# Attention's projections in halves between its transposes, and the transposes of context and normed rows one pair ahead

**Profiler page.** How to read it: one execution, slowest core, us unless ns; L and a number is a source line. 1 busy time by engine, 2 the same in 40 slices (tenths; PEclk the granted TensorE clock), 3 DMA queues, 4 the chain that set the end, 5 groups by cost and what they waited for, 6 DMA issues and landing times.

```text
span 700.5 us, 14869 instructions
## 1 busy us (share of the span) xinstructions
PE 636.0 (91%) x4276; PEld 528.5 (75%) x4277; DVE 483.9 (69%) x1077; ACT 301.0 (43%) x685; POOL 347.9 (50%) x404
## 2 busy tenths in 40 slices
PE   8889899899898868689999999999999999999994
PEld 7768777778686656578887878878788788787873
DVE  6656676667874648877676667667667667667796
ACT  5445554555554242135444444444444344344331
POOL 3870010010122428896767767767897498000574
PEclk9989999999999597899999999999999999999997
DMA  9956325145501111444526426426454533010354
GB/s 288 400 221 256 125 102 223 48 178 211 212 31 46 68 50 44 170 144 172 172 85 211 157 98 210 153 95 216 130 198 137 165 133 107 30 37 22 91 146 133
DMA packets 48178, 100.07 MB, mean 143 GB/s; under 512 B 4624, under 2 KB 23824, under 8 KB 48144
## 3 DMA queue, kind: packets, MB, share of 16 engines
q0 software_dynamic: 11120, 48.24, 20.8%
q1 hardware_dynamic: 36320, 51.06, 20.5%
q10 hardware_dynamic: 704, 0.33, 0.2%
HBM read 58.19 MB, written 39.19 MB: 139 GB/s over the span
## 4 chain that ended last, share of the span: by engine, by line
PE 75%; DVE 11%; ACT 5%; issue 5%; DMA 2%; POOL 1%; SPq 0%; DVEq 0%; ACTq 0%; POOLq 0%
PE ps_s L657 29%; PE ps_o L704 9%; PE ps_o L708 5%; PE ps_t L557 5%; PE ps_o L569 4%; PE ps_s L545 4%; PE ps_t L671 3%; PE ps_t L484 3%; PE ps_x L484 3%; ACT probT L832 2%; DVE x_all L1403 2%; PE ps_s L540 2%; PE ps_x L679 1%; PE ps_s L671 1%; DVE ag L1313 1%
## 5 line engine op out<-in xcount | busy, mean ns | idle before, releaser
L657 PE MATMUL ps_s<-ring,xTh 128*128 (+1 forms) x644 | 192.2, 421 | 0.6 <-DVE xTl L1327 0.5
L657 PEld LDWEIGHTS ps_s<-ring,xTh 128*128 128x128 f32 x644 | 111.6, 192 | 18.2 <-issue 1.0
L1313 DVE TENSOR_TENSOR ag<-ps_s,up_bias 128x512 f32<-128x512 f32 x145 | 99.9, 689 | 12.0 <-PE ps_s L657 7.6
L657 PE MATMUL ps_s<-ring,xTl 128*128 (+1 forms) x322 | 101.2, 396 | 0.0
L1437 POOL TENSOR_TENSOR ring<-stage,ring 128x512 fp32r<-128x512 f32 x80 | 100.5, 1288 | 1.2
L704 PE MATMUL ps_o<-ring,hTh 128*128 x258 | 95.8, 409 | 1.1 <-DVE hTl L1322 1.0
L1425 POOL TENSOR_TENSOR ve<-mv,eps 128x2 f32<-128x2 f32 x16 | 4.0, 247 | 181.6 <-DVE mv L1122 142.2
L708 PE MATMUL ps_o<-ring,hTl 128*128 (+1 forms) x322 | 91.6, 284 | 0.0
L899 ACT ACTIVATE ps_s<-ag 128x256 f32<-128x256 f32 x161 | 62.6, 389 | 51.1 <-DVE ag L1313 46.9
L906 ACT ACTIVATE hTh<-ps_t 128x256 fp32r<-128x256 f32 x118 | 45.3, 384 | 91.2 <-PE ps_t L671 87.3
L1318 DVE TENSOR_TENSOR ag<-ag,ps_s 128x256 f32<-128x256 f32 x161 | 67.8, 421 | 20.4 <-ACT ps_s L899 2.1
(11 more groups left out here) (253 smaller groups left out, 1259.4 us busy)
## 6 DMA issues: line engine op xcount, KB each, us to landing
rows_in<-y_row SPq DMA_DIRECT2D x8, 3328.0 KB, 11.3
stage<-in_w POOLq DMA_DIRECT2D x12, 1536.0 KB, 6.8
stage<-in_w POOLq DMA_DIRECT2D x12, 768.0 KB, 5.3
up_bias<-in_bias POOLq DMA_DIRECT2D x12, 768.0 KB, 4.5
xrow<-rows_in SPq DMA_DIRECT2D x43, 128.0 KB, 2.3
rows_out<-y_row SPq DMA_DIRECT2D x43, 128.0 KB, 1.7
cbuf<-in_ctx SPq DMA_DIRECT2D x8, 256.0 KB, 3.0
xn_all<-xn2p SPq DMA_DIRECT2D x8, 256.0 KB, 2.3
```

The lines of the kernel that those rows point to most:

```text
L657: last = pe_.matmul(ps_s[:, i, :], x[:, c, :], weights(place, off + c * full + i * 2 * D, 2 * D), start=n == 0, stop=n == 5)
L1313: vec.tensor_tensor(ag[i][:, :, :].rearrange("p a n -> p (a n)"), ps_s[:, i, :], bias, ALU.add)\
```

**Starting point.**

- median of three runs: 698.32 us
- the profiled execution: 702.4 us, span 700.5 us
- PE busy: 636.0 us (91%)
- DVE busy: 483.9 us (69%)
- ACT busy: 301.0 us (43%)
- POOL busy: 347.9 us (50%)
- mean granted TensorE clock: 0.958

**Computes.**

```python
def layer(x, ctx):                        # x, ctx: 16 x 128 x 256, 16 heads of 16
    xn = layernorm(x)
    q, k, v = xn @ Wq.T + bq, ctx @ Wk.T + bk, ctx @ Wv.T + bv
    att = q @ k.T / sqrt(16)              # per batch and head
    att = where(masked, -1e9, att)        # padding and subsequent mask
    x = x + softmax(att) @ v
    xn = layernorm(x)
    ys = geglu(xn @ Ws1 + bs1) @ Ws2 + bs2            # shared expert
    w = top-2 softmax of (xn @ Wr + br) / 1.5         # 12 routed experts
    return x + ys + sum_e w[e] * (geglu(xn @ We1[e] + be1[e]) @ We2[e] + be2[e])
```

**Patch.** The plan by units gives way to one order for all engines: `k0 k1 q0 (n) q1 v r l cT xT`, with `cT` and `xT` for the pair two ahead. A projection is issued in two parts (two groups of heads, or two batches for `v`), each in a gap of its own: unit 0 has k0 first half, k0 second half, k1 first half; unit 1 k1 second half and q0's halves; unit 2 q1's halves and v's first half; unit 3 v's second half, r, and then behind the values l, cT, xT. ScalarE makes both copies of `probT` before it takes the unit's projection, and VectorE does the shift first and then the steps. The first pair does cT and xT twice; loads of context come one pair earlier, fills of `rows_in` somewhat later. `l` now waits for the step directly before it.

```diff
-    PLAN = [["cT", "xT", "k0"], ["v", "k1"], ["r", "q0"], ["q1", "l"]]
-    PROJ = [s for unit in PLAN for s in unit if s not in "rl"]
-    HI = [s for s in PROJ if s != "v"]
+    PROJ = ["k0", "k1", "q0", "q1", "v"]
+    AHEAD = ["cT", "xT"]
+    HI = ["k0", "k1", "q0", "q1", "cT", "xT"]
+    LAST_HI = 6
     FIRST = ["cT", "k0", "xT", "k1", "q0", "q1", "v"]
     first_bank = [ps_x[:, :], ps_t[:, 1, :]] + [ps_s[:, j, :] for j in range(4)] + [ps_x[:, :]]
 
@@ -300,24 +301,34 @@
     def batch_in(p):
         return BATCH_OF.get(p) if isinstance(p, int) else None
 
-    def steps(p, n, first, last):
-        plan = [s for s in PLAN[n] if (s not in "rl" or not first) and (s in "rl" or not last)]
-        return ["n"] + plan if n == 2 and batch_in(p) is not None else plan
-    def before(p, n, k, first, last):
-        base = len(PROJ) if first else 9 * p + 5
-        if isinstance(p, int):
-            base += sum(1 for q in BATCH_OF if q < p)
-        return base + sum(len(steps(p, m, first, last)) for m in range(n)) + k
-    def bank_of(p, par, n, k, first, last):
-        return before(p if isinstance(p, int) else par, n, k, first, last) % 2
-    def index_of(s, p, first, last):
-        n = [s in unit for unit in PLAN].index(True)
-        return before(p, n, steps(p, n, first, last).index(s), first, last)
+    def order(p, first, last):
+        if last:
+            return ["n", "r", "l"]
+        if first:
+            return AHEAD + PROJ + AHEAD
+        todo = ["k0", "k1", "q0"] + (["n"] if batch_in(p) is not None else []) + ["q1", "v", "r", "l"]
+        return todo + ([] if isinstance(p, int) and p == PAIRS - 2 else AHEAD)
+    def base_of(p, first):
+        if first:
+            return len(FIRST)
+        return 9 * p + len(FIRST) + sum(1 for q in BATCH_OF if isinstance(p, int) and q < p) \
+            - (2 if isinstance(p, int) and p == PAIRS - 1 else 0)
+    def index_of(s, p, first, last, again=False):
+        todo = order(p, first, last)
+        return base_of(p, first) + (todo.index(s, todo.index(s) + 1) if again else todo.index(s))
+    def bank_of(s, p, par, first, last, again=False):
+        return index_of(s, p if isinstance(p, int) else par, first, last, again) % 2
+    def hi_index(s, p, first, again=False):
+        if first:
+            return LAST_HI + (AHEAD + ["k0", "k1", "q0", "q1"] + AHEAD).index(s, 3 if again else 0)
+        return LAST_HI + 8 + (p - 1) * 6 + HI.index(s)
 
...
             def router(s, q, idx, bank):
-                pe.wait_ge(xb_free, idx - (0 if isinstance(idx, int) and idx in (PAIR_STEPS_END - 1, PAIR_STEPS_END + 1) else 1))
-                ps = step_bank[bank]
                 if s == "r":
+                    pe.wait_ge(xb_free, idx - 1)
                     pe.wait_ge(xn2_ready, q + 1)
-                    last = transposes(ps, xn2p, 2)
+                    last = transposes(step_bank[bank], xn2p, 2)
                 else:
+                    pe.wait_ge(xb_free, idx)
                     for b in range(2):
                         for c in range(KC):
-                            last = pe_.matmul(ps[:, b * E:(b + 1) * E], xn2T[:, c, b * P:(b + 1) * P], wr[:, c, :],
-                                              start=c == 0, stop=c == KC - 1)
+                            last = pe_.matmul(step_bank[bank][:, b * E:(b + 1) * E], xn2T[:, c, b * P:(b + 1) * P],
+                                              wr[:, c, :], start=c == 0, stop=c == KC - 1)
                 last.then_inc(xb_ready, 1)
 
...
+                todo = order(p, first, last)
+                tail = first or "xT" in todo
+                def put(s, parts=(0, 1), again=False):
+                    if s not in todo:
+                        return
+                    idx, bank = index_of(s, p, first, last, again), bank_of(s, p, par, first, last, again)
+                    if s == "n":
+                        rank_step(idx, bank, batch_in(p))
+                    elif s in ("r", "l"):
+                        router(s, p - 1, idx, bank)
+                    else:
+                        step(s, p + (2 if s in AHEAD and (again or not first) else 1), idx, bank, parts=parts)
                 for n in range(4):
                     if n == 0:
-                        pe.wait_ge(xb_free, before(p, 0, 0, first, last) - (1 if first else 0))
+                        if first:
+                            pe.wait_ge(xb_free, len(FIRST) - 1)
+                        else:
+                            ahead = 0 if isinstance(p, int) and p == PAIRS - 1 else len(AHEAD)
+                            pe.wait_ge(xb_free, base_of(p, first) - ahead)
+                            pe.wait_ge(masks_ready, 2)
+                            pe.wait_ge(router_in, 32)
+                    scores(p, par, n)
+                    prev = not (first and n == 0)
+                    U, pn, ppar, pbatch = p * 4 + n - 1, (n - 1) % 4, par if n else 1 - par, p * 2 + (n - 1) // 2
+                    if prev:
+                        prob_transposes(U, pn, 0)
+                    if n == 0 and first:
+                        put("cT")
+                        put("xT")
+                        put("k0")
+                    elif n == 0:
+                        put("k0", (0,))
+                    elif n == 1:
+                        put("k1", (0, 1) if first else (1,))
+                    elif n == 2:
+                        put("n")
+                        put("q1", (0,))
+                    else:
+                        put("v", (1,))
+                        if last:
+                            put("l")
+                    if prev:
+                        prob_transposes(U, pn, 1)
                     if n == 0 and not first:
-                        pe.wait_ge(masks_ready, 2)
-                        pe.wait_ge(router_in, 32)
-                    scores(p, par, n)
-                    rest = list(enumerate(steps(p, n, first, last)))
-                    prev = not (first and n == 0)
-                    pn, ppar, pbatch = (n - 1) % 4, par if n else 1 - par, p * 2 + (n - 1) // 2
-                    def next_step():
-                        if rest:
-                            k, st = rest.pop(0)
-                            idx, bank = before(p, n, k, first, last), bank_of(p, par, n, k, first, last)
-                            if st == "n":
-                                rank_step(idx, bank, batch_in(p))
-                            elif st in ("r", "l"):
-                                router(st, p - 1, idx, bank)
-                            else:
-                                step(st, p + 1, 1 - par, idx, bank)
+                        put("k0", (1,))
+                    elif n == 1:
+                        put("q0", (0,))
+                    elif n == 2:
+                        put("q1", (1,))
+                        if last:
+                            put("r")
+                    elif n == 3 and not last:
+                        put("r")
                     if prev:
-                        prob_transposes(p * 4 + n - 1, pn, 0)
-                    next_step()
-                    if prev:
-                        prob_transposes(p * 4 + n - 1, pn, 1)
-                    next_step()
-                    if prev:
-                        values(p * 4 + n - 1, pn, ppar, pbatch)
-                    next_step()
+                        values(U, pn, ppar, pbatch)
+                    if n == 0 and not first:
+                        put("k1", (0,))
+                    elif n == 1:
+                        put("q0", (1,))
+                    elif n == 2:
+                        put("v", (0,))
+                    elif n == 3 and not last:
+                        put("l")
+                        if tail:
+                            put("cT", again=first)
+                            put("xT", again=first)
                     if n % 2 == 0 and prev:
                         out_transposes(pbatch)
...
+                todo = order(p, first, last)
+                def put(s, again=False):
+                    if s not in todo:
+                        return
+                    idx, bank = index_of(s, p, first, last, again), bank_of(s, p, par, first, last, again)
+                    if s == "r":
+                        router(s, idx, bank)
+                    else:
+                        step(s, 1 - par, idx, bank)
+                if first:
+                    put("cT")
+                    put("xT")
+                    exp(p * 4, 0)
+                    put("k0")
+                else:
+                    prob_copy(p * 4 - 1, 0)
+                    prob_copy(p * 4 - 1, 1)
+                    put("k0")
+                    out_copy(p * 2 - 1)
+                    exp(p * 4, 0)
+                prob_copy(p * 4, 0)
+                prob_copy(p * 4, 1)
+                put("k1")
+                exp(p * 4 + 1, 1)
+                put("q0")
+                prob_copy(p * 4 + 1, 0)
```

(143 more changed lines are left out.)

**Outcome.** New time over old: 1.0046, so close to no change.

The changed kernel takes 705.86 us (median, 698.23 to 710.23) where the kernel before takes 700.01 us in the same comparison (696.43 to 706.23). The ratio is 1.0046, with a 95% interval of 1.0024 to 1.0069: slower by about half a per cent. The changed kernel's times fall into two groups, nine up to 701.2 us and the others from 703.7 us on. Among the executions that are compared, the time goes with the granted clock: the nine fastest (698.2 to 701.2 us) had a mean clock of 0.956 to 0.964, those at 0.947 or less took 705.7 to 707.9 us.

A forecast was written before the change was run, and what follows sets the result against it. TensorE was taken to set the pace in attention. Saving 3 us over six pairs and 1 us of the ranks' wait from 698.3 us gave 694.3 us; the prediction was 694.5 us, range 686 to 703.

The forecast's parts named there:

- TensorE sets the pace, and its waits lie in the gaps for the copies of probabilities: Attention stage: TensorE bounds it; recorded waits total 13.5 us between 50 and 200 us, the largest inside units, mainly for probT.
- A gap with half a projection still loses 0.15 to 0.3 us to the copy's round trip: Gaps between transposes: a half loses 0.15 to 0.3 us; cT, xT, r lost 0.5 to 0.6, whole projections nothing.
- l would wait for r's copy, 0.5 us, against 0.3 us saved at the scores: Same unit as r: l waits about 0.5 us for r's copy; scores stop waiting for the logits, saving 0.3 us.
- 0.5 us saved per pair: Attention pairs: net saving 0.5 us each over six pairs, 3 us, mainly from half of v before unit 2's output transposes.
- 1 us saved of the wait for the ranks' input: Pairs that wait for the ranks' input, 3.1 us once: 1 us saved, with q0 still preceding the choice on VectorE.
- The saving of a steady pair over six pairs is the kernel's, and the experts behind follow unchanged: Whole kernel: six pairs save 3 us, the ranks' wait 1 us; the experts after attention stay unchanged, giving 694.3 us.
- The way to the other side: Every gap loses 0.33 us, unit 3 is crowded, 1.2 us lost per pair, about 706 us; slower by over 0.5%: 0.20.

**Why the prediction was wrong.**

The forecast was 694.5 us, range 686 to 703, faster; measured were 705.86 us, and slower by 0.46% (1.0024 to 1.0069).

**The main cause** is a new wait in the first pair, which the forecast did not look for. The change has VectorE norm the rows of pair 2 before the softmax shift of pair 0's last unit, while GpSimd, which owes it the inverse deviation, is still converting the shared expert's weights. VectorE stood still for 5.65 us, and TensorE's next transposes waited with it; behind the wait TensorE's granted clock was at 0.50 for 6.8 us. With only that deviation computed before the conversion, the changed kernel went from 1.0046 to 1.0000 of the kernel before (700.34 us), and with TensorE's gaps in the last pair filled in both cases, from 1.0037 to 0.9919. The same edit of the kernel before gave 0.9982, which can't be told from nothing.

**The second cause** is the granted clock in the last pair. In the traces it stood at 0.50 for 41 us there in the changed kernel (and again with the deviation computed first), and for 21 us before. With TensorE's gaps in that pair filled by useless matmuls as well, the kernel took 695.57 us, ratio 0.9919, against 1.0000 without the filling. Filled, but with the wait left in, it took 702.51 us, which can't be told from the changed kernel. Why the changed kernel stays longer at the lower clock, though TensorE's steps in its last pair are the same, is open: the start of that pair shifted by several microseconds between the runs, and the stretch of 41 us came at both places. It is not fixed in the kernel before either: of its last pair there are two traces without filling, and it took 36.4 us in one and 32.0 us in the other. The filling did not help the kernel before measurably (0.9994). Over all timed executions the mean granted clock was 0.949 for the changed kernel (35) and 0.963 for the kernel before (the 40 beside the experiments).

Point by point:

- *TensorE sets the pace, and its waits lie in the gaps for the copies of probabilities.* Right. Recorded waits from 50 to 200 us fell from 13.5 to 5.8 us.
- *A gap with half a projection still loses 0.15 to 0.3 us to the copy's round trip.* Right in size: from transposes to transposes 1.42 us pass with a half in between, as with cT before. None of it is recorded as idle; by an estimate from the spacing of the matmuls the half ends its issue at 111.12 us and the transposes start at 111.33, which is 0.2 us lost.
- *l would wait for r's copy, 0.5 us, against 0.3 us saved at the scores.* Right in kind. The weight load of l waited 0.38 us.
- *0.5 us saved per pair.* The sign was right and the size too small: a steady pair went from 27.90 to 26.93 us, 0.97 us. With whole projections in the changed order it took 28.94 us, so the halves are worth 2.0 us per pair there; the rest of the change, cT and xT moved ahead above all, costs 1.0 us.
- *1 us saved of the wait for the ranks' input.* Wrong: 3.1 us before, 3.2 us after. Counted from the start of pair 5, VectorE had the choice ready at 17.8 us instead of 18.9, but TensorE, with its own gaps shorter, came to the ranks at 15.0 instead of 16.2 us.
- *The saving of a steady pair over six pairs is the kernel's, and the experts behind follow unchanged.* This is the step that failed. It took the rows of a steady pair for all pairs and put nothing on the first and the last, without asking where in pair 0 the rows of pair 2 would come from, and it took the clock as given. In place of nothing, the wait in pair 0 cost 0.5% (1.2% with the last pair filled), and the clock in the last pair 0.8% once the wait was gone.
- *The forecast as a number.* With both the wait removed and the last pair filled the kernel took 695.57 us, 1.1 us from the forecast. That this is so near is in part luck: the saving per pair was twice the forecast, the ranks gave nothing, and the two edits are not part of the change.
- *The way to the other side: halves too short, 1.2 us lost per pair, 706 us.* The time came by luck and not by this way. The steady pairs gained.

In the Trainium skill, the page "TensorE: Matmul & The Clock Gate" tells, in "HAM oscillation — how this bites in real kernels", of a clock that is lowered again and again by TensorE's waits for a DMA between its groups of matmuls. For the last pair the trace does not agree: the longest recorded wait from 224 to 263 us was 0.78 us, TensorE was busy 35.3 of the 42 us from 222 to 264 us, and the clock stayed at 1.2 GHz. At the end of pair 0 it is nearer, with VectorE and GpSimd in the place of the DMA: TensorE waited 1.73 us up to 49.6 us and 1.23 us up to 53.0 us, and the clock fell at 52.3 us. That page of the Trainium skill has a second case, in "A second HAM failure mode: psum-queue depth-cycling": many short idle times between groups of matmuls, by which the clock goes back and forth between its two levels. The last pair is nearer to this one, though its clock stayed low and did not go back and forth, and the filled gaps agree with it: with them the long stretch at 0.50 was gone.

**What to carry to other kernels.**

When a step is moved one turn ahead, follow each of its inputs back in the first turn, through the in-order queue of every engine that makes one of them: there a small computation may stand behind setup work that used to be harmless. A filler pays by how much of the round trip it covers in every gap, so two halves in two gaps beat a whole one in one gap and nothing in the next, even where a half covers the trip only in part. When a schedule change gains in the steady part and the kernel doesn't get faster, lay the stage starts of both traces side by side, with the granted clock beside them, before doubting the gain. And compare more than one trace of each kernel before a difference in the clock is put down to the change.

**What the runs showed of the hardware.**

The granted clock stayed at 1.2 GHz through 41 us, from 223 to 264 us of the changed kernel's trace, in which TensorE was busy for 84% of the time and never waited over 0.8 us. With matmuls added to its gaps it returned within a few microseconds (0.81 from 225 to 230 us, 1.00 from 230 us). At the lower clock the same four transposes took 1.11 us instead of 0.66 us. And one trace is a poor price for it: the trace of the filled kernel before showed pair 7 shorter by 3.5 us, where ten timed executions showed no gain, and two traces of the same last pair without filling took 36.4 and 32.0 us.
